# Projections and output products of an attention kernel on two 64-row TensorE tiles, cut into half pieces and put into other gaps

## The edit

A projection no longer takes 128 rows of x^T at a time. x^T and the weights are stored on both halves of the partitions (64 rows each, four chunks c instead of two chunks a), and each pass is two matmuls, one on each 64-row tile: q on one and k on the other for one token tile, or v for two token tiles. The output product is split in the same way, and its two parts add up in PSUM. One PSUM tensor of two banks now serves all the pieces in turn. A projection of q and k is split over two slots by c, an output product over two slots by part; ten of the sixteen slots hold a piece instead of eight. VectorE takes the pieces in the new order. x_parts and xT have twice their size: GpSimd writes every 64 columns of x twice, and the transposing DMA moves twice the data. At setup ScalarE builds the weights of the upper half.

```diff
-        x16 = sb("x_parts", [P, 2, 2, D], F16)
-        xT = sb("xT", [P, 2, 2, 2, 2, P], F16)
+        x16 = sb("x_parts", [P, 2, 2, 4, 2, COMP], F16)
+        xT = sb("xT", [P, 2, 2, 2, 4, P], F16)
...
-        PIECES = ("q a", "k a", "q b", "k b", "out 0", "out 1", "v a", "v b")
+        PIECES = {0: "qk a", 1: "qk a", 3: "out 0", 4: "out 0", 6: "qk b", 7: "qk b", 9: "out 1", 10: "out 1", 12: "v", 13: "v"}
+        PART = {0: 0, 1: 1, 3: 0, 4: 1, 6: 0, 7: 1, 9: 0, 10: 1, 12: 0, 13: 1}
...
-                G.tensor_tensor(x16[:, :, 0], xt[:], by, ALU.mult).then_inc(PL_X.sem, 1)
+                for tile in range(2):
+                    of_tile = xinv[:, k, tile:tile + 1].unsqueeze(2).unsqueeze(3).to_broadcast([P, 4, 2, COMP])
+                    G.tensor_tensor(x16[:, 0, tile], xt[:, tile].rearrange("p (c r) -> p c r", r=COMP).unsqueeze(2).to_broadcast([P, 4, 2, COMP]),
+                                    of_tile, ALU.mult).then_inc(PL_X.sem, 1)
...
-                G.tensor_tensor(x16[:, :, 1], xt[:], x16[:, :, 0], ALU.subtract).then_inc(PL_X.sem, 1)
+                G.tensor_tensor(lo, twice, hi, ALU.subtract).then_inc(PL_X.sem, 1)
...
                 if norm_group:
                     turn, divide = norm(g - 1, hg % 2 == 0)
                     turn(0)
+                    divide(0)
                     turn(1)
-                    divide(0)
-                scale_next()
-                if norm_group:
-                    divide(1)
+                for k, u in enumerate((ua, ub)):
+                    if prep:
+                        take_qk(u, k, hg % 2)
+                        squares(u)
+                        inverse_norms(u)
+                        normalise(u, k, 16 * (g + 4))
+                    if two:
+                        if hg == 2 and k == 0:
+                            dve.wait_ge(y_biased, b * ST + ST)
+                        add_proj(n, po, two[k])
+                    if prep:
+                        low_parts(u, k)
+                    if k == 0:
+                        scale_next()
+                        if norm_group:
+                            divide(1)
...
-            def project(m, k, buf, out_, parts_of_c=range(2)):
-
-                for a in parts_of_c:
+            def project(slot, tiles, buf, banks, done, part=None):
+
+                for c in range(4) if part is None else (2 * part, 2 * part + 1):
                     for xp, wp in ((0, 0), (1, 0), (0, 1)):
-                        mm = pe.matmul(out_, xT[:, buf, k, xp, a, :], wqkv[:, wp, a, m, :], start=(a == 0 and xp == wp),
-                                       stop=(a == 1 and wp == 1), skip_group_check=True)
-                return mm
...
+                        for e in range(2):
+                            r = slice(64 * e, 64 * e + 64)
+                            mm = pe.matmul(banks[:, e, 0:D], xT[r, buf, xp, tiles[e], c, :], wqkv[r, wp, c, slot, :],
+                                           start=(c == 0 and xp == wp), stop=(c == 3 and wp == 1), tile_position=(64 * e, 0),
+                                           skip_group_check=True)
+                if part != 0:
+                    mm.then_inc(done, 1)
+
+            def out_proj(n, hp, i, part):
+
+                t0 = OGROUPS[i]
+                DV_OT.wait(pe, n, "n0" if t0 < 4 else "n1")
+                if part:
+                    pe.wait_ge(proj_half, n * NOG + i + 1)
+                for e in range(2):
+                    t, r = e ^ part, slice(64 * e, 64 * e + 64)
+                    mm = pe.matmul(pr[:, t, 0:D], ot[r, P * (t0 + t):P * (t0 + t) + P], wo[r, hp, :], start=(part == 0),
+                                   stop=(part == 1), tile_position=(64 * e, 0), skip_group_check=True)
+                mm.then_inc(proj_done if part else proj_half, 1)
```

More of the change, by code:

```diff
@@ L126, in attention @@
         parts = sb("parts", [P, 2, 2, HEADS, 4, DH], F16)
-        wqkv = sb("wqkv", [P, 2, 2, 3, D], F16)
+        wqkv = sb("wqkv", [P, 2, 4, 2, D], F16)
         wo = sb("wo", [P, 2, D])
@@ L148, in attention @@
         wtmp = base[:, 2560:3072].rearrange("p (m o) -> p m o", m=2)
-        wfull = prob[:, 3:5, :].rearrange("p a b -> p (a b)")[:, 0:1536].rearrange("p (a m o) -> p a m o", a=2, m=3)
+        wfull = prob[:, 3:5, :].rearrange("p a b -> p (a b)").rearrange("p (c m o) -> p c m o", c=4, m=2)
         psS = ctx.enter_context(nc.psum_tensor("psS", [P, 2, T], F32))
         psO = ctx.enter_context(nc.psum_tensor("psO", [P, 2, 512], F32))
-        pr0 = ctx.enter_context(nc.psum_tensor("pr0", [P, 512], F32))
-        pr1 = ctx.enter_context(nc.psum_tensor("pr1", [P, 512], F32))
+        pr = ctx.enter_context(nc.psum_tensor("pr", [P, 2, 512], F32))
         j_loaded = sem("j_loaded")
@@ L170, in attention @@
         v_staged = sem("v_staged")
+        proj_half = sem("proj_half")
         proj_done = sem("proj_done")
@@ L174, in attention @@
         DV_S = Steps(sem("dve_scale"), ["max", "clamp", "pow", "inv", "un", "unv"])
-        PL_X = Steps(sem("pool_x"), ["hi", "xs", "lo"])
+        PL_X = Steps(sem("pool_x"), ["hi0", "hi1", "xs", "lo"])
         x_turned = sem("x_turned")
@@ L178, in attention @@
         sp_passed = sem("sp_passed")
-        PE_QK = Steps(sem("pe_qk"), ["q", "k"])
+        PE_QK = Steps(sem("pe_qk"), ["qk"])
         PE_V = Steps(sem("pe_v"), ["v"])
@@ L185, in attention @@
                       + [f"out{s}" for s in range(ST)])
-        DV_NORM = Steps(sem("dve_norm"), ["o0", "o1", "r0", "m0", "r1", "m1"])
+        DV_NORM = Steps(sem("dve_norm"), ["o0", "r0", "m0", "o1", "r1", "m1"])
         DV_OT = Steps(sem("dve_ot"), ["n0", "n1"])
@@ L219, in pairs_ahead @@
             return {"last": 0, "last but one": min(NHG - 1 - hg, 2)}.get(edge, 2)
-        OGROUPS = [(0, 0), (1, 2), (0, 4), (1, 6)]
+        OGROUPS = [0, 2, 4, 6]
         NOG = len(OGROUPS)
-        PIECES = ("q a", "k a", "q b", "k b", "out 0", "out 1", "v a", "v b")
+        PIECES = {0: "qk a", 1: "qk a", 3: "out 0", 4: "out 0", 6: "qk b", 7: "qk b", 9: "out 1", 10: "out 1", 12: "v", 13: "v"}
+        PART = {0: 0, 1: 1, 3: 0, 4: 1, 6: 0, 7: 1, 9: 0, 10: 1, 12: 0, 13: 1}
         @block.sync
@@ L242, in turn_x @@
                 if not (isinstance(w, int) and w < 2):
-                    PE_V.wait(sp, 2 * (w - 2) + 1, "v")
+                    PE_V.wait(sp, w - 2, "v")
                     sp.sem_inc(sp_passed, 1)
-                sp.dma_start_transpose(xT[:, k].rearrange("p k t a b -> p (k t a) b"),
-                                       x16[:].rearrange("p k t d -> p (k t d)")).then_inc(x_turned, 16)
+                sp.dma_start_transpose(xT[:, k].rearrange("p t k c b -> p (t k c) b"),
+                                       x16[:].rearrange("p t k c e r -> p (t k c e r)")).then_inc(x_turned, 16)
             def turn_qk(u, k, par, s):
@@ L310, in split_x @@
                 G, by = nc.gpsimd, xinv[:, k].unsqueeze(2).to_broadcast([P, 2, D])
+                twice = xt[:].rearrange("p k (c r) -> p (k c) r", r=COMP).unsqueeze(2).to_broadcast([P, 8, 2, COMP])
+                hi, lo = (x16[:, t].rearrange("p k c e r -> p (k c) e r") for t in range(2))
                 DV_S.wait(pool, w, "inv")
@@ L313, in split_x @@
                     pool.wait_ge(x_turned, 16 * w)
-                G.tensor_tensor(x16[:, :, 0], xt[:], by, ALU.mult).then_inc(PL_X.sem, 1)
-                PL_X.wait(pool, w, "hi")
+                for tile in range(2):
+                    of_tile = xinv[:, k, tile:tile + 1].unsqueeze(2).unsqueeze(3).to_broadcast([P, 4, 2, COMP])
+                    G.tensor_tensor(x16[:, 0, tile], xt[:, tile].rearrange("p (c r) -> p c r", r=COMP).unsqueeze(2).to_broadcast([P, 4, 2, COMP]),
+                                    of_tile, ALU.mult).then_inc(PL_X.sem, 1)
+                PL_X.wait(pool, w, "hi1")
                 G.tensor_tensor(xt[:], xt[:], by, ALU.mult).then_inc(PL_X.sem, 1)
                 PL_X.wait(pool, w, "xs")
-                G.tensor_tensor(x16[:, :, 1], xt[:], x16[:, :, 0], ALU.subtract).then_inc(PL_X.sem, 1)
+                G.tensor_tensor(lo, twice, hi, ALU.subtract).then_inc(PL_X.sem, 1)
             split_x(0, 0)
@@ L389, in _ @@
             nc.scalar.activation(jt[:, 1:2], jt[:, 0:1], ACT.Exp, scale=0.1 / D).then_inc(act_setup, 1)
+            act.wait_ge(w_loaded, 16 * NW)
+            for i in range(4):
+                for o in range(4):
+                    nc.scalar.activation(wfull[64:P, i, :, o * COMP:o * COMP + COMP], wbase[64:P, 1:3, o ^ i, :], ACT.Copy,
+                                         scale=SIGN.get((i, o), 1.0)).then_inc(act_setup, 1)
             def body(g, hg, b, par, edge):
@@ L444, in _ @@
             for i in range(4):
-                rows = slice(64 * (i % 2), 64 * (i % 2) + 64)
                 for o in range(4):
@@ L448, in _ @@
                     cols = slice(o * COMP, o * COMP + COMP)
```

(111 more changed lines are left out.)

## The program it belongs to

```python
# x: (16, 1024, 256); 16 heads of 16; quat_linear is a 256x256 product whose weights are built from four 64x64 blocks with signs
q = quat_norm(quat_linear(x, qW, qb)); k = quat_norm(quat_linear(x, kW, kb)); v = quat_linear(x, vW, vb)
scores = einsum('bthd,bshd->bhts', q_, k_) * Dh ** -0.5 + mean(sin(J[:T])) * 0.1
out = einsum('bhts,bshd->bthd', softmax(scores), v_).reshape(B, T, D)
x = layernorm(x + quat_linear(out, oW, ob))
x = layernorm(x + moe_ffn(x))        # 16 experts, 4 taken, and a shared one; the change does not touch it
```

## Where the time went without the edit

| what | value |
|---|---|
| median of three runs | 4027.31 us |
| profiled execution, its time | 4025.83 us |
| its span in the profile | 4023.9 us |
| TensorE (PE) busy | 3781.5 us (94%) |
| VectorE (DVE) busy | 3086.8 us (77%) |
| ScalarE (ACT) busy | 2495.5 us (62%) |
| exponentials (line 398), 2048 of them | 1950.2 us busy, 328.2 us idle before, 320.1 of it for PE |
| granted TensorE clock over the span | 0.977 |

### One profiled run, no edit

One profiled execution on the slowest core, in us unless ns is written; L12 is line 12 of the kernel. 1 busy time (PEld: TensorE's weight loads), 2 busy tenths in 40 slices (PEclk: granted clock), 3 DMA queues, 4 the chain that ended last, 5 costly groups with the idle time before them and its releaser, 6 DMA issues. The chain is left out here.

```text
span 4023.9 us, 80271 instructions
## 1 busy us (share of the span) xinstructions
PE 3781.5 (94%) x25370; PEld 1667.2 (41%) x25498; DVE 3086.8 (77%) x8405; ACT 2495.5 (62%) x2984; POOL 540.8 (13%) x1395
## 2 busy tenths in 40 slices
PE   2899999999999999999999769999999999999998
PEld 1222222222222222223222146666666666666665
DVE  8677777777777777777774378888888888888887
ACT  0799888888898898889899723333333333333332
POOL 3222222122212221221221000000000000000000
PEclk7899999999999999999999979999999999999999
DMA  3222122222222222222221020000000000000000
GB/s 72 64 59 69 44 70 69 55 59 69 70 48 69 69 65 48 65 69 69 48 66 43 32 47 22 21 21 21 21 21 21 21 21 21 21 16 21 21 21 16
DMA packets 432463, 177.95 MB, mean 44 GB/s; under 512 B 347216, under 2 KB 431840, under 8 KB 432096
## 3 DMA queue, kind: packets, MB, share of 16 engines
q1 hardware_dynamic: 425008, 170.72, 16.6%
q10 hardware_dynamic: 7088, 3.02, 0.3%
HBM read 56.25 MB, written 33.55 MB: 22 GB/s over the span
## 5 line engine op out<-in xcount | busy, mean ns | idle before, releaser
L398 ACT ACTIVATE prob<-psS 128x1024 f32<-128x1024 f32 x2048 | 1950.2, 1028 | 328.2 <-PE psS L697 320.1
L709 PE MATMUL psO<-prob,v_stat 128*32 128x512 f32 x8192 | 1103.1, 611 | 0.7 <-ACT prob L398 0.4
L1017 ACT ACTIVATE sig<-psG,unscale 128x512 f32<-128x512 f32 x384 | 263.8, 687 | 1098.1 <-PE psG L1301 1098.1
L697 PE MATMUL psS<-qk 64*128 64x512 f16 x4096 | 748.3, 389 | 51.5 <-DMA qk<-parts 24.9
L697 PEld LDWEIGHTS psS<-qk 64*128 64x128 f16 x4096 | 195.1, 93 | 1145.1 <-ACT prob L398 864.1
L1301 PE MATMUL psG<-xT,w_f 128*128 128x512 f16 x2304 | 561.1, 380 | 18.0 <-DVE w_f L1068 17.9
L1321 PE MATMUL psD<-w_f,hid 128*128 128x256 f16 x4608 | 565.6, 273 | 7.0 <-DVE hid L1079 0.3
L1301 PE MATMUL psU<-xT,w_f 128*128 128x512 f16 x2304 | 561.2, 380 | 0.0
L1321 PEld LDWEIGHTS psD<-w_f,hid 128*128 128x128 f16 x4608 | 450.7, 98 | 128.7 <-DVE hid L1079 0.6
L1168 DVE SCALAR_TENSOR_TENSOR sig<-psG,unscale,sig 128x512 f32<-128x512 f32 x384 | 286.8, 747 | 206.8 <-ACT sig L1017 201.7
L662 PE MATMUL pr<-wqkv,xT 128*128 128x256 f16 x2160 | 302.4, 277 | 46.1 <-DVE y L558 30.4
(11 more groups left out here) (179 smaller groups left out, 3282.3 us busy)
## 6 DMA issues: line engine op xcount, KB each, us to landing
x_tile<-in_L_attn_x SPq DMA_DIRECT2D x64, 256.0 KB, 2.8
y<-in_L_attn_x SPq DMA_DIRECT2D x16, 1024.0 KB, 5.3
x<-y SPq DMA_DIRECT2D x16, 1024.0 KB, 4.4
xb<-x SPq DMA_DIRECT2D x32, 512.0 KB, 3.8
out<-yb SPq DMA_DIRECT2D x32, 512.0 KB, 2.9
qk<-parts SPq DMA_TRANSPOSE x128, 3.7
xT<-x_parts SPq DMA_TRANSPOSE x64, 2.7
w_f<-in_L_ffn_gate_w SPq DMA_DIRECT2D x2, 512.0 KB, 14.7
```

The lines of the kernel that those rows point to most:

```text
L398: nc.scalar.activation(prob[:, n % 8, :], psS[:, n % 2, :], ACT.Exp, scale=DH ** -0.5 / (QS * QS)).then_inc(exp_done, 1)
L697: mm = pe.matmul(psS[:, n % 2, 512 * e:512 * e + 512], qk[r, par, 1, pair, P * s:P * s + P], qk[r, par, 0, pair, 512 * h:512 * h + 512], s ...
L709: mm = pe.matmul(psO[32 * j:32 * j + 32, h, :], vstat[:, s, j].rearrange("p a d -> p (a d)"), prob[:, (4 * s + 2 * h + j // 2) % 8, 512 * ...
L1017: nc.scalar.activation(sig[:, c % 2, :], psG[:, c % 2, :], ACT.Sigmoid, scale=unscale[:, 0:1]).then_inc(sig_done, 1)
```

## Timing with the edit

Change in run time: +0.29%.

The changed kernel took 4039.2 us, the median of nine runs (4038.05 to 4040.21), against 4027.92 us before (nine runs). The ratio is 1.0029, with a 95% interval of 1.0019 to 1.0039: 0.3% slower, a small difference but one clear of the noise, where 3917 us was forecast.

A forecast was written before the change was run, and what follows sets the result against it. TensorE sets the pace in attention and can give back some 11% before ScalarE binds. Gains of 100 (changeover) + 25 (VectorE waits) - 15 (uneven steps), near 110 us, take 4027.92 us to 3917 us; range 3850 to 4050.

The forecast's parts named there:

- VectorE's chain of 8.2 us per token tile: In attention, VectorE's work per token tile was said to just fit between its slots, with one PSUM tensor serving every piece.
- about when v wants the banks: The second output add on VectorE was expected around when v's projection needs the shared PSUM banks; no separate size given.
- Waits of the projections for VectorE: TensorE's projection waits in attention, 40.8 us in the profiled stretch, should shrink with wider spacing, worth perhaps 25 us in all.
- The changeover: TensorE between score pairs and pieces: two exposed 0.1 us loads on each of eight pieces hide, about 100 us over 64 groups.
- The rival that was named: On TensorE, two weight loads per 256-column pass do not hide, giving about 4080 us; slower overall was given 0.25.
- Uneven steps: In attention, three steps carry two half pieces and one none, so ScalarE binds in light steps, starves in heavy: 15 us lost.

## Looking back

### Why the prediction was wrong

**The main cause.** The change took 4039.2 us, where 3917 us was forecast and 4027.9 us stood before. It won TensorE some 80 us (77 us less busy time) and lost as much again in waits (91 us more idle time), above all because GpSimd's part of the change held up VectorE. GpSimd has to write x twice for the two halves; its split of x into high and low parts grew from about 3.3 to 5.8 us per group, and the new order of VectorE put that split beside the sum of squares of the second token tile. Steps of VectorE that read two operands from SBUF were held while GpSimd's operation ran: an addition of 0.42 us took 2.25 us, the output sum that stands behind it in VectorE's program came late, and TensorE, which may write v's projection only when that sum has read the PSUM banks, stood about 1.5 us ahead of v in nearly every group (71.5 us in 49 waits between 300 and 2000 us). With x written once in the groups (the second copies left out, so that the results are not those of the change), and everything on TensorE and in VectorE's program left as in the change, the wait was gone and the time was 3946.8 us instead of 4039.2. With GpSimd's low parts done twice it was 4234.6 us. Whether the change pays when the doubled split is moved to another place in the group was not run.

The Trainium skill states this on "SBUF — State Buffer", in "Summary: rules for kernel authors": when a VectorE operation has two SBUF inputs and GpSimd reads SBUF too, the one issued second fully blocks until the first has finished. The traces agree: in the changed kernel and in the one that writes x once the addition began second and ended 0.28 us behind GpSimd's operation, whatever that one's length, while taking q and k, which reads one operand from PSUM, kept its 0.75 us.

**The step that failed** was that VectorE's chain of 8.2 us per token tile "just fits between its slots". That length was read in the old order, where GpSimd's split did not lie on the chain. The prediction named no cost at all for GpSimd's doubled work. It should have asked what runs beside the chain in the new order: the scale of x now follows the first token tile, so the split starts when the second tile's chain starts. From the taking of q and k to the output sum that chain lasted 10.4 us instead, against 7.9 us for the first tile's, on which no split lies. And since the output sum was to come "about when v wants the banks", there was little slack for it: with x written once the chain lasted 8.7 us, and v started 0.35 us behind the sum.

The trace of the kernel before could have warned of it. There the split lay beside the scaling of the attention output (line 548), which took 0.42 us for the half without GpSimd beside it and 1.19 us for the half with it, and ended 0.29 us behind GpSimd's operation:

```profile
1175.78 0.42 DVE L548 TENSOR_TENSOR o_norm<-osb,rden 128x256 f32<-128x256 f32 x1
1178.73 1.04 POOL L316 TENSOR_TENSOR x_tile<-x_tile,x_inv 128x512 f32<-128x512 f32 x1
1178.87 1.19 DVE L548 TENSOR_TENSOR o_norm<-osb,rden 128x256 f32<-128x256 f32 x1
```

**Waits of the projections for VectorE "should shrink"** with the wider spacing, worth 25 us. The opposite: 71.5 us between 300 and 2000 us, where 40.8 us had stood. The spacing could do it, though: both with x written once and with the new order on 128-row pieces TensorE had none of these waits in that stretch.

**The changeover** was right in kind. The forecast gave each of eight pieces per group two exposed weight loads of 0.1 us, 100 us in all, that go when a piece has the scores' shape. A piece in that shape starts 0.22 us behind the score pair instead of 0.32, and six passes take 0.66 us instead of 0.76. With the order and the ten slots of the change but 128-row pieces the kernel took 4033.9 us; against the 3946.8 us with 64-row pieces and x written once that is 87 us, about 0.14 us a slot. "TensorEngine Tiling (Array Packing)" of the Trainium skill, under "Key Properties", says that changing the tiling mode drains TensorE. The trace is in line with it, with about 0.1 us at each edge of a piece; whether a drain or an exposed load makes up this 0.1 us no run here separates.

**The rival that was named** (two weight loads per 256-column pass do not hide, about 4080 us) did not happen: six passes of two matmuls take 0.66 us, 0.11 us a pass. The time came out on the slower side by another way. That it still lies inside the stated range of 3850 to 4050 us says nothing for the reasoning: a gain and a loss of nearly the same size cancelled.

**Uneven steps** (some with two half pieces, one with none), put at 15 us, were sized too small: TensorE's waits for exponentials are 37.5 us over the kernel against 5.9 us before, and they stay at 37.7 us with x written once. That run won some 80 us and not 110; these waits and the setup named next are part of the difference.

**The last 11 us** above the kernel before are in part the setup, for which the forecast had no term: the first exponential starts at 123.44 us instead of 116.57, which is 6.9 us. What the rest is made of was not taken apart.

### What to carry to other kernels

When a change gives one engine more work and reorders another, draw up what will run at the same time: an engine that is idle most of the span, as GpSimd is here with 17% busy, can still hold up the chain that matters, if its operations fall on steps of that chain which cannot run beside them. A chain's length read from the old trace holds only for its old neighbours. And where a large gain on the bottleneck leaves the time unchanged, look first for instructions whose code did not change and whose mean duration did.

### What the runs showed of the hardware

VectorE's steps were not slowed by GpSimd in proportion but held: 0.42 us became 1.26 us beside an operation of 1.57 us, and 2.25 us beside one of 2.47 us, and each time the step ended 0.28 us behind GpSimd's. It holds in the other direction too: with x written once, GpSimd's low parts of 512 elements took 1.57 us where a two-operand step of VectorE had begun 0.14 us earlier, and 1.16 us in an early group (at 172.18 us) where they began first and VectorE's step was held instead. Nor is it two-operand steps alone: in the kernel before, a one-operand step on 8 elements (line 60, for the layer norm) took 1.06 us on average, where it lay beside the split, and 0.16 us in the changed kernel, where it did not.

A wait of TensorE can cost more than its length. In the changed kernel the 57 waits for output sums lasted 1.2 to 1.8 us, and the granted clock was 1.00 in the 3 us behind all but one of them; behind that one, of 1.77 us, it was 0.50. With GpSimd's low parts done twice these waits lasted 3.1 to 3.6 us, and behind 47 of 56 the granted clock of the next 3 us was lower, 0.50 to 0.75: behind one of 3.33 us it was 0.50 for the following 3 us, and a half piece took 1.46 us instead of 0.82.
